# Recurrence, norm, route, low-rank layer, norm and attention operands: six stages as one program

## The edit

The stages for the recurrence, the norm, the route, the low-rank layer, the second norm and the operands are deleted. In their place one block, `stage_middle`, calls classes whose steps each engine runs in a fixed order. The chunks of the norms and of the low-rank layer are taken in the order 0, 2, 1, 3, in which the recurrence finishes them (first half of both batch rows, then the second half). The norms are by chunk, their root is on GpSimd, and routing is by halves of the tiles. The recurrence's features use four banks instead of six, and its arrays lie in the memory of the operand stacks. The operands use the banks of the low-rank layer when these come free. The low-rank weights are loaded once, and kept for the last layer. The loops of the layer are written out. The last low-rank layer and the first attention keep their order.

```diff
--- before.py
+++ after.py
@@ -322,128 +322,6 @@
...
-def stage_operands(core, xT, weights, scale, stacks, v_tok):
...
-def stage_recurrence(core, x, xT, weights):
...
-def stage_lora_route(core, xT, weights, lowT, picksT, gate):
...
-def stage_lora(core, x, xT, weights, lowT, picksT, spread, gate, out):
...
+SLOTS = (0, 2, 1, 3)
...
         self.shared.wait_filled(act, ("norm", self.k, c))
-        out = self.xT[:, c * CW:(c + 1) * CW]
+        out = self.xT[:, self.places[c] * CW:(self.places[c] + 1) * CW]
...
     def side(self, n):
-        return self.shared.small_ps if n % 2 else self.shared.banks[:, 5, :]
+        return self.sides[n % 2]
...
-            xt = self.core.x[:, c * CHUNK + j, :]
+            xt = self.core.x[:, self.tiles[c][j], :]
             last = dve.scalar_tensor_tensor(xt, self.shared.banks[:, 4, j * P:(j + 1) * P],
                                             self.gate[:, h, j0 + j:j0 + j + 1], xt, ALU.mult, ALU.add)
...
+    def spread_picks(self, pool):
+        pool.tensor_copy(self.spread[:, :].rearrange("p (q r) -> p q r", r=RANK),
+                         field(self.core.masks, MASKS, "ident")[:, :, None].to_broadcast([P, P, RANK])
+                         ).then_inc(self.spread_ready.sem, 1)
+    def wait_added(self, dve, c):
+        dve.wait_ge(self.added.sem, self.added.at(c + 1))
...
+class Recurrence:
+    USES = 5
+    BANKS = 4
...
+    def features_pe(self, pe):
+        for n, (name, b, h) in enumerate(self.FEATURES):
+            if n >= self.BANKS:
+                pe.wait_ge(self.read.sem, self.read.at(n - self.BANKS + 1))
+            w = field(self.weights, W_REC, "in")[:, self.BLOCK[name] * P:(self.BLOCK[name] + 1) * P]
+            pe.matmul(self.shared.banks[:, n % self.BANKS, :], w, self.xT[:, self.at(b, h)], start=True,
+                      stop=True).then_inc(self.feat_ready.sem, 1)
...
+class PlainOperands:
...
+    def project(self, pe, c):
+        if c >= 2:
+            pe.wait_ge(self.rest_ready.sem, self.rest_ready.at(2 * (c - 1)))
+            pe.wait_ge(self.high_ready.sem, self.high_ready.at(2 * (c - 1)))
+            pe.wait_ge(self.v_ready.sem, self.v_ready.at(c - 1))
+        for i, name in enumerate("qk"):
+            last = pe.matmul(self.bank(c, i), field(self.weights, W_ALI, name), self.xT[:, c * CW:(c + 1) * CW],
+                             start=True, stop=True)
+        last.then_inc(self.turned.sem, 1)
+        for j in range(CHUNK):
+            t = CHUNK * c + j
+            last = pe.matmul(self.v_bank(c)[:, j * P:(j + 1) * P], self.xT[:, t * P:(t + 1) * P],
+                             field(self.weights, W_ALI, "v"), start=True, stop=True)
+        last.then_inc(self.vps_ready.sem, 1)
+    def set_ones(self, pool):
+        pool.memset(self.v_tok[:, :, :, DH:DH + 1], 1.0).then_inc(self.ones_set.sem, 1)
+    def rest_of(self, dve, c):
+        for i in range(2):
+            dve.wait_ge(self.high_ready.sem, self.high_ready.at(2 * c + i + 1))
+            if c >= 1:
+                dve.wait_ge(self.low_ready.sem, self.low_ready.at(2 * (c - 1) + i + 1))
+            dve.scalar_tensor_tensor(self.rest[:, i, :], self.bank(c, i), self.scale if i == 0 else 1.0,
+                                     self.parts[:, c % 2, self.place(i, 0), :], ALU.mult,
+                                     ALU.subtract).then_inc(self.rest_ready.sem, 1)
+    def copies(self, act, c):
+        act.wait_ge(self.turned.sem, self.turned.at(c + 1))
+        if c >= 2:
+            act.wait_ge(self.stored[c % 2].sem, self.stored[c % 2].at(16 * (c // 2)))
+        for i in range(2):
+            act.mul(self.parts[:, c % 2, self.place(i, 0), :], self.bank(c, i),
+                    self.scale if i == 0 else 1.0).then_inc(self.high_ready.sem, 1)
+        for i in range(2):
+            act.wait_ge(self.rest_ready.sem, self.rest_ready.at(2 * c + i + 1))
+            act.copy(self.parts[:, c % 2, self.place(i, 1), :], self.rest[:, i, :]).then_inc(self.middle_ready.sem, 1)
+        act.wait_ge(self.vps_ready.sem, self.vps_ready.at(c + 1))
+        if c == 0:
+            act.wait_ge(self.ones_set.sem, self.ones_set.at(1))
+        b, t0 = divmod(CHUNK * c, SEQ_TILES)
+        v_of = self.v_tok[:, b * HEADS:(b + 1) * HEADS, t0:t0 + CHUNK, 0:DH].rearrange("p h j d -> p j h d")
+        act.copy(v_of, self.v_bank(c).rearrange("p (j g d) -> p j g d", j=CHUNK, d=DH)).then_inc(self.v_ready.sem, 1)
...
+    def store(self, sp, c):
+        if c == CHUNKS // BATCH:
+            for s in self.stored:
+                sp.wait_ge(s.sem, s.at(16))
+            load_stacks(self.core, sp, 0, self.stacks)
+        sp.wait_ge(self.high_ready.sem, self.high_ready.at(2 * c + 2))
+        sp.wait_ge(self.low_ready.sem, self.low_ready.at(2 * c + 2))
+        sp.dma_start(self.stacks.parts[:, :, c * CW:(c + 1) * CW].rearrange("a p n -> p a n"),
+                     self.parts[:, c % 2, :, :]).then_inc(self.stored[c % 2].sem, 16)
+def stage_middle(core, shared, rec, first, lora, second, operands, loads, loaded, fixed_rows):
+    nc = core.nc
+    F, ALL = lora.F, lora.ALL
+    LAST = CHUNKS - 1
+    with nc.Block() as block:
+        @block.tensor
+        def _(pe):
+            rec.features_pe(pe)
+            rec.sums_pe(pe, 0)
+            rec.out_pe(pe, 0)
+            rec.sums_pe(pe, 1)
+            rec.out_pe(pe, 1)
+            for c in (0, 1):
+                first.turn(pe, c)
+            pe.wait_ge(*loaded)
+            lora.logits(pe, 0)
+            rec.wait_features(pe)
+            for n in range(F):
+                lora.up_base(pe, n)
+            for c in (0, 1):
+                lora.low(pe, c)
+            first.turn(pe, 2)
+            lora.turn_picks(pe, 0)
+            rec.wait_ring(pe)
+            for i in range(2):
+                lora.choose(pe, 0, i)
+            first.turn(pe, 3)
+            lora.up_first(pe, 0)
+            lora.up_first(pe, 1)
+            lora.up_second(pe, 0)
+            for n in range(ALL):
+                c, m = divmod(n, F)
+                if c != 1 and m in (0, 2) and c + 1 < CHUNKS:
+                    lora.choose(pe, c + 1, m // 2)
+                if n + 2 < ALL:
+                    lora.up_first(pe, n + 2)
+                if n + 1 < ALL:
+                    lora.up_second(pe, n + 1)
+                if n == 5:
+                    for i in range(2):
+                        lora.choose(pe, 2, i)
+                lora.down(pe, n)
+                if n == 0:
+                    lora.logits(pe, 1)
+                if n in (1, 2):
+                    lora.low(pe, n + 1)
+                if n == 3:
+                    lora.turn_picks(pe, 1)
+                if c and m == 3:
+                    second.turn(pe, c - 1)
+            for c in range(CHUNKS):
+                if c < 2:
+                    pe.wait_ge(lora.second_relu.sem, lora.second_relu.at(ALL - 2 + 2 * c))
+                    pe.wait_ge(lora.side_used.sem, lora.side_used.at(2 + 2 * CHUNKS))
+                if c == 2:
+                    second.turn(pe, LAST)
+                second.wait_xT(pe, SLOTS.index(c))
+                operands.project(pe, c)
+        @block.scalar
+        def _(act):
+            rec.features_act(act)
+            for c in (0, 1):
+                first.copy(act, c)
+            act.wait_ge(*loaded)
+            lora.exp(act, 0)
+            for c in (0, 1):
+                lora.copy_low(act, c)
+            first.copy(act, 2)
+            lora.copy_picks(act, 0)
+            first.copy(act, 3)
+            lora.relu_first(act, 0)
+            lora.relu_first(act, 1)
+            lora.relu_second(act, 0)
+            for n in range(ALL):
+                c, m = divmod(n, F)
+                if n + 2 < ALL:
+                    lora.relu_first(act, n + 2)
+                if n + 1 < ALL:
+                    lora.relu_second(act, n + 1)
+                if n in (1, 2):
+                    lora.copy_low(act, n + 1)
+                if n == 1:
+                    lora.exp(act, 1)
+                if n == 3:
+                    lora.copy_picks(act, 1)
+                if c and m == 3:
+                    second.copy(act, c - 1)
+            for c in range(CHUNKS):
+                if c == 2:
+                    second.copy(act, LAST)
+                operands.copies(act, c)
+        @block.vector
+        def _(dve):
+            rec.keys_dve(dve)
+            for h in range(HALVES):
+                rec.products_dve(dve, h)
+            rec.times_dve(dve, 0)
+            for b in range(BATCH):
+                rec.add_dve(dve, 0, b)
+                first.stats(dve, b)
+            rec.times_dve(dve, 1)
+            for c in (0, 1):
+                first.scale(dve, c)
+            for b in range(BATCH):
+                rec.add_dve(dve, 1, b)
+                first.stats(dve, 2 + b)
+            dve.wait_ge(*loaded)
+            lora.route_scores(dve, 0)
+            first.scale(dve, 2)
+            lora.route_picks(dve, 0)
```

(159 more changed lines are left out.)

634 lines of the change are left out of this document (131 added, 503 removed).

## The computation

```python
    def _L1_attn_a_ref(x, lower_bound, W_in, W_out):
        ...
        feat = x @ W_in
        V, Q, Fg = jnp.split(feat, 3, axis=-1)
        V = jax.nn.gelu(V, approximate=False)
        Q = jax.nn.gelu(Q, approximate=False)
        Fg = jax.nn.sigmoid(Fg)
        V = V.reshape(n, b, h, e)
        Q = Q.reshape(n, b, h, e)
        Fg = Fg.reshape(n, b, h, e)
        lb = lower_bound.reshape(h, e)
        lam = lb + (1.0 - lb) * Fg
        K = 1.0 - lam

        def step(S, inp):
            lam_t, k_t, v_t, q_t = inp
            S = lam_t[..., :, None] * S + k_t[..., :, None] * v_t[..., None, :]
            o_t = jnp.einsum('bhk,bhkv->bhv', q_t, S)
            return (S, o_t)
        S0 = jnp.zeros((b, h, e, e), dtype=x.dtype)
        _, o = jax.lax.scan(step, S0, (lam, K, V, Q))
        o = o.reshape(n, b, d)
        return o @ W_out

    def _L1_attn_b_ref(x, w_attn, w_proj):
        ...
        qkv = x @ w_attn.T
        q, k, v = jnp.split(qkv, 3, axis=-1)
        ...
        att = jax.nn.softmax(att, axis=-1)
        ...
        return y @ w_proj.T

    def _L1_ffn_ref(hidden_states, wi, bi, wo, bo, lora_A, lora_B, gate_w, gate_b):
        ...
        logits = jnp.einsum('bsd,ed->bse', hidden_states, gate_w) + gate_b
        scores = jax.nn.softmax(logits, axis=-1)
        top_v, top_i = jax.lax.top_k(scores, TOP_K)
        val_sum = top_v.sum(axis=-1)
        out = jnp.zeros_like(hidden_states)
        for e in range(E):
            count = (top_i == e).sum(axis=-1).astype(hidden_states.dtype)
            gate = count * val_sum
            inter = jnp.einsum('bsd,fd->bsf', hidden_states, wi) + bi + jnp.einsum('bsr,fr->bsf', jnp.einsum('bsd,rd->bsr', hidden_states, lora_A[e]), lora_B[e])
            h = jax.nn.relu(inter)
            expert_out = jnp.einsum('bsf,df->bsd', h, wo) + bo
            out = out + gate[..., None] * expert_out
        return out
    x = L0_attn_a_x
    x = x + _L0_attn_a_ref(_layernorm(x, axis=-1), L0_attn_a_Wq, L0_attn_a_Wkv, L0_attn_a_Wo, L0_attn_a_bo, L0_attn_a_ln_g, L0_attn_a_ln_b)
    x = x + _L0_ffn_ref(_layernorm(x, axis=-1), L0_ffn_router_w, L0_ffn_w1, L0_ffn_w2)
    x = x + _L0_attn_b_ref(_layernorm(x, axis=-1), L0_attn_b_ln_scale, L0_attn_b_ln_bias, L0_attn_b_qkv_kernel, L0_attn_b_out_kernel)
    x = x + _L0_ffn_ref(_layernorm(x, axis=-1), L0_ffn_router_w, L0_ffn_w1, L0_ffn_w2)
    x = x + _L1_attn_a_ref(_layernorm(x, axis=-1), L1_attn_a_lower_bound, L1_attn_a_W_in, L1_attn_a_W_out)
    x = x + _L1_ffn_ref(_layernorm(x, axis=-1), L1_ffn_wi, L1_ffn_bi, L1_ffn_wo, L1_ffn_bo, L1_ffn_lora_A, L1_ffn_lora_B, L1_ffn_gate_w, L1_ffn_gate_b)
    x = x + _L1_attn_b_ref(_layernorm(x, axis=-1), L1_attn_b_w_attn, L1_attn_b_w_proj)
    x = x + _L1_ffn_ref(_layernorm(x, axis=-1), L1_ffn_wi, L1_ffn_bi, L1_ffn_wo, L1_ffn_bo, L1_ffn_lora_A, L1_ffn_lora_B, L1_ffn_gate_w, L1_ffn_gate_b)
    return x
```

## Where the time went without the edit

| | us |
|---|---|
| median of three runs | 1078.58 |
| the profiled execution's own time | 1078.2 |
| its span in the trace | 1075.6 |

### Profiler output for the unedited kernel

One profiled execution on the slowest core, in us unless ns is written; L12 is line 12 of the kernel. 1 busy time (PEld: TensorE's weight loads), 2 busy tenths in 40 slices (PEclk: granted clock), 3 DMA queues, 4 the chain that ended last, 5 costly groups with the idle time before them and its releaser, 6 DMA issues. The chain is left out here.

```text
span 1075.6 us, 18208 instructions
## 1 busy us (share of the span) xinstructions
PE 932.8 (87%) x6700; PEld 471.8 (44%) x6700; DVE 702.4 (65%) x1537; ACT 588.1 (55%) x1121; POOL 203.0 (19%) x441
## 2 busy tenths in 40 slices
PE   3427999999989999789999769975799999998898
PEld 2212333333337775456777344543333333333454
DVE  4968999998425656567564563453889999841542
ACT  1233678878766664224776423334367777884332
POOL 0550233222210022301000100003022322211100
PEclk9755899999999999899999889987579999998999
DMA  4041112100011000000000010015211210000000
GB/s 102 31 130 48 32 56 95 32 4 2 1 64 46 1 2 1 1 1 1 1 2 1 1 35 1 0 25 162 59 32 53 75 32 3 3 2 1 1 21 20
DMA packets 22430, 31.59 MB, mean 29 GB/s; under 512 B 5808, under 2 KB 14384, under 8 KB 22064
## 3 DMA queue, kind: packets, MB, share of 16 engines
q1 hardware_dynamic: 22344, 30.46, 9.7%
HBM read 22.71 MB, written 7.34 MB: 28 GB/s over the span
## 5 line engine op out<-in xcount | busy, mean ns | idle before, releaser
L1506 ACT ACTIVATE probs<-score_ps 128x512 f32<-128x512 f32 (+2 forms) x640 | 312.4, 570 | 87.1 <-PE score_ps L1360 84.6
L1433 DVE TENSOR_REDUCE negmax<-side_ps 128x2 f32<-128x1024 f32 (+3 forms) x256 | 286.1, 1169 | 27.8 <-PE side_ps L1325 27.1
L1360 PE MATMUL score_ps<-q_stack,k_stack 54*128 54x512 bf16 (+3 forms) x768 | 167.6, 347 | 5.9 <-ACT probs L1506 3.2
L1383 PE MATMUL sums_ps<-probs,v_tok 128*9 128x512 f32 (+3 forms) x1536 | 162.7, 502 | 1.2 <-ACT sums L1496 1.0
L1325 PE MATMUL side_ps<-k_stack,q_stack 54*128 54x512 bf16 (+3 forms) x768 | 138.2, 368 | 8.4 <-DVE negmax L1433 7.6
L2584 DVE SCALAR_TENSOR_TENSOR x<-banks,share,x 128x128 f32<-128x128 f32 x256 | 71.9, 344 | 75.7 <-PE banks L2535 74.9
L2535 PEld LDWEIGHTS banks<-w_moe,square 128*128 128x128 f32 x768 | 100.6, 192 | 46.9 <-issue 41.7
L1544 POOL TENSOR_SCALAR_AFFINE_SELECT probs<-probs 128x512 f32<-128x512 f32 (+1 forms) x120 | 77.7, 665 | 150.9 <-ACT probs L1506 142.7
L2535 PE MATMUL banks<-w_moe,square 128*128 128x128 f32 x768 | 101.6, 275 | 0.8 <-DVE x L2584 0.4
L2520 PE MATMUL banks<-xT_first,w_moe 128*128 128x512 f32 x192 | 100.5, 609 | 0.0
L1360 PEld LDWEIGHTS score_ps<-q_stack,k_stack 54*128 54x128 bf16 x768 | 54.1, 96 | 91.6 <-ACT probs L1506 69.3
(11 more groups left out here) (309 smaller groups left out, 1271.4 us busy)
## 6 DMA issues: line engine op xcount, KB each, us to landing
parts_rot<-parts SPq DMA_DIRECT2D x4, 768.0 KB, 3.7
q_stack<-rows SPq DMA_DIRECT2D x192, 2.0 KB
parts_ali<-parts SPq DMA_DIRECT2D x4, 768.0 KB, 4.2
w_pair<-w_pair SPq DMA_DIRECT2D x1, 2561.0 KB, 8.9
w_moe<-w_moe SPq DMA_DIRECT2D x1, 1540.0 KB, 7.8
q_stack<-parts_rot SPq DMA_DIRECT2D x16, 96.0 KB
k_stack<-parts_rot SPq DMA_DIRECT2D x16, 96.0 KB
q_stack<-parts_ali SPq DMA_DIRECT2D x16, 96.0 KB
```

The lines of the kernel that those rows point to most:

```text
L1360: last = pe.matmul(score_slot(m)[:, at:at + b - a], k_stack[own(s), first + kt * P:first + (kt + 1) * P], q_stack[own(s), first + a:first ...
L1383: last = pe.matmul(sums_ps[j * SLOT:j * SLOT + DH + 1, a - half * CW:b - half * CW], v_tok[:, g * GROUP + j, kt, :], probs[:, (g * N + i) ...
L1433: last = dve.tensor_reduce(negmax[:, :, pair, first:first + step * (len(segments) - 1) + 1:step], bank[:, :, 0:len(segments) * n_keys * P] ...
L1506: act.activation(probs[:, u % PROBS_RING, j, 0:w], score_slot(m)[:, 0:w], ACT.Exp).then_inc(exp_done.sem, 1)
```

## Forecast, written ahead of the run

TensorE was taken to bound the first low-rank layer, chains of short dependent steps its two ends. Front 5, middle -5, back 12 and borders and weights 3 sum to 15 us less: 1063.5 us, between 1058 and 1070 us.

## On the chip

Run time went down by 1.5%.

The changed kernel takes 1062.54 us (median of four runs, 1062.01 to 1062.77) against 1078.46 us before (four runs): ratio 0.9851, 95% interval 0.9833 to 0.9868.

A forecast was written before the change was run, and what follows sets the result against it.

The forecast's parts named there:

- Front: Ahead of the low-rank layer: 19 us instead of 28 after the last statistics, VectorE 4 us more before; 5 us less.
- The 3 us: Whole changed part: about 3 us less for dropped stage borders and for weights loaded earlier.
- Middle: Low-rank layer: work put between hidden blocks, sixteen sums take 61 us like the last layer's 60.4, 5 us more.
- Back: Last sum to second attention: 6 us to first rest, then unchanged 17.2; 23.3 us against 35.1, 12 us less.
- The way to the other side: Low-rank layer: VectorE's routing and scaling hold sums at 5 us each, costing 20 us; about 1085 us; slower 0.04.
- The clock as a rival: Both norms' waits: TensorE's clock falling there is the cause; kept busy, the kernel before takes 1068 us or less; no chance given.

The follow-up runs named there:

- the control: The changed kernel itself, nothing changed, run again on the same chip as the repeats with back undone and front undone: 1062.86 us.

## Looking back

### Why the prediction was right

**The main cause.** The change brought 15.9 us because dependent chains of short steps (norm, routing, operands) no longer stand in line with the low-rank layer. Between the recurrence's start and the layer's first hidden sum 9.4 us went (55.7 to 46.3 us), between its last sum and the second attention 11.4 us (35.1 to 23.7 us), and the layer paid 4.5 us for what was put into it (55.9 to 60.4 us). The rows where the chains met their stage show it, first in the kernel before, then in the changed one: the start of the routing on VectorE, and the first operand projection on TensorE.

```profile
644.08 0.29 DVE L1986 TENSOR_TENSOR scores<-logits_ps,w_lora 128x128 f32<-128x128 f32 x1 [6.63 <-PE logits_ps L1952]
...
727.10 3.75 PE L371 MATMUL turned_ps<-xT,ali 128*128 128x512 f32 x4 [0.93 <-PEq L200]
```

```profile
634.75 0.23 DVE L2457 TENSOR_TENSOR scores<-small_ps,w_lora 128x64 f32<-128x64 f32 x1 [0.19 <-PE small_ps L2409]
...
712.97 1.88 PE L2886 MATMUL banks<-xT,ali 128*128 128x512 f32 x4
```

The routing started 14.4 us behind the end of the recurrence's last statistics before and 0.6 us behind it after (629.66 to 644.08, 634.14 to 634.75): norm, transposes and logits of the first half had been done meanwhile. The projection started 13.4 us behind the last hidden sum before and 2.2 us after. Putting the second norm's scaling and turning back behind the layer, and nothing else, made that last way 33 us and cost 1.6 us of the median in one measurement (1064.1 us) and 5.3 us in another (1068.1 us beside 1062.9 us for the changed kernel); 4 to 5 us of the longer way came back in the attention, which ran at a slightly higher granted clock there (0.91 and 0.92 against 0.89 and 0.90). Putting the first norm and all the routing back ahead of the layer cost 9.8 us (1072.6 us beside 1062.9 us), but in an order that made the front 7 us longer than the old one, so this is no price of the overlap alone. With both put back, still as one program, the kernel took 1081.0 us, slower than before (ratio 1.0045, 1.0015 to 1.0075).

**Total.** Forecast 1063.5 us in a range of 1058 to 1070 us; measured 1062.5 us. The agreement to 1 us is partly luck: the three stretches gained 16.3 us where 15 were forecast, and what lies ahead of them took 1.9 us more in the profiled execution. Against another 23 runs of the kernel before (median 1075.95 us) the gain was 13.1 us.

**Front: sum near, terms off.** I forecast 5 us less in the front, beside 3 us for dropped stage borders and earlier weights, 8 us together. Measured were 9.4 us. VectorE's last statistics ended 2.5 us later (30.1 us behind the recurrence's start against 27.5 us), not 4, and the first sum started 16.3 us behind them, not 19. The 3 us had no row behind them, and no run isolates them. In the kernel before no engine waits for the low-rank weights between the recurrence and the first sum, so their earlier load saves nothing there. Behind the layer, 2 us of the 11.4 remained with the overlap taken out of both ends (33.0 against 35.1 us), and that is the most that the runs show for borders and the other form of the norm.

**Middle: right, in part by chance.** I forecast 61 us by the last layer, which already ran interleaved in 60.4 us, and it took 60.4 us. But the two don't hold the same: this layer also carries three chunks of the next norm, and without their scaling and turning it took 59.5 us. Taking out the second half's norm and routing gave back 3.9 us. The three transposed norms cost 0.9 us and not the 3 us that I had read from transposes at half the clock: in the layer, at full clock, the four products of a chunk's turning take 0.60 us.

**Back: sum near, both terms off.** I forecast 6 us from the last sum to an operand's first rest and an unchanged 17.2 us from there to the attention. Measured were 4.7 and 19.0 us, 23.7 us in sum against my 23.3 (6 and 17.2 are 23.2). The first was an estimate of mine, and too long; that the errors cancel is luck. The second grew because the last chunk's scaling had come to stand between the first two rests:

```profile
715.52 1.29 DVE L2903 SCALAR_TENSOR_TENSOR rest<-banks,parts 128x512 f32<-128x512 f32 x2 [0.27 <-ACT parts L2912]
...
717.69 2.27 POOL L2927 TENSOR_TENSOR parts<-rest,parts 128x512 bf16<-128x512 f32 x2
717.77 2.78 DVE L1631 TENSOR_SCALAR normed<-x,moments,rstd 128x128 f32<-128x128 f32 x4 [0.96 <-POOL rstd L1611]
...
720.47 1.27 DVE L2903 SCALAR_TENSOR_TENSOR rest<-banks,parts 128x512 f32<-128x512 f32 x2
```

These are rows of the changed kernel: the second chunk's rest starts 5.0 us behind the first, 3.0 us in the kernel before. With the scaling and turning of all four chunks put ahead of the first rest instead, the way from there to the attention took 17.4 and 17.0 us. Moving the last scaling behind the second rest didn't pay: TensorE then waited 5.3 us for it instead of 2.3 and went on at half the clock, and the way grew to 20.9 us. So the place is a compromise between two waits.

**The way to the other side** did not come about: I feared 5 us for every hidden sum, some 20 us in all and 1085 us. The fifteen intervals took 60.4 us, 4.0 us each. Three were over 5 us: 5.6 and 5.9 us at the second half's routing, which are 3.9 and 4.0 us where that routing is taken out, and one of 6.7 us in the middle of the layer, which stays there.

**The clock as a rival.** In the 22 us before the layer TensorE ran at 0.69 of its clock in the kernel before, and in 11 us behind it at 0.52. With it kept busy in both norms' waits the clocks there were 0.92 and 0.84, yet the first sum came 1.0 us sooner and the way from the last sum to the attention got 0.5 us shorter, and the time stayed (ratio 0.9991, 0.9968 to 1.0014).

### What to carry to other kernels

Where a bound stage is fenced by chains of short steps on other engines, estimate the gain by stretches: from the first dependent step to the stage's first output, the stage itself as another stage that already interleaves, and from its last output to the next bound stage. Don't count merging stages into one program as a gain by itself: here the merged program with the overlap taken out was slower than six stages, in part for its order of steps. Look for work that can start before its stage used to start. When you put a part back to price it, compare the stretch with the old kernel's too: if it is longer than it was, the experiment prices its own order as well. When a step is moved between two others, look at who waits for each of the three.

### What the runs showed of the hardware

VectorE's scaling of four 128x128 tiles took 1.11 us where GpSimd was idle, and 2.78 and 2.91 us where GpSimd worked on 128x512 arrays in the same time. The Trainium skill's "SBUF — State Buffer", section "Who interferes with whom", says that a VectorE instruction in a two-port mode and a GpSimd instruction block each other for a whole instruction; the trace fits this: two of the four took 1.16 and 1.19 us, as long as one of GpSimd's instructions (1.16 us), and the other two 0.33 us.

The granted clock of the same code differs from execution to execution. With only the last scaling moved, a step behind the layer, the untouched front took 51.5 us against 46.4 us in the control. Stretches at the same distance (44.0 us) behind the recurrence's start, first with the scaling moved, then the control's:

```profile
646.40:650.40 4.00, 4.00 (x15) 2.43 (x13) 1.29 (x2) 1.01 (x2) 0.00 (x0) 0.50 0.09 18
```

```profile
648.10:652.10 4.00, 4.00 (x13) 1.43 (x12) 1.29 (x2) 2.60 (x5) 0.00 (x0) 1.00 0.15 25
```

TensorE was busy throughout in both, at 1.2 GHz in one and at 2.4 GHz in the other, so the front of a single trace can be off by 5 us.
